# Cross-attentions: the copy of the rows of maxima moves from VectorE to ScalarE

### What does this kernel compute?

```python
qc = _heads(x @ Wcq + bcq)
kc = _heads(cross_input @ Wck + bck)
vc = _heads(cross_input @ Wcv + bcv)
attc = jnp.einsum('bhqd,bhkd->bhqk', qc, kc) * scale
y = y + jnp.einsum('bhqk,bhkd->bhqd', jax.nn.softmax(attc, axis=-1), vc)
```

### Which lines change?

The function that copies the rows is taken out of VectorE's program and put into ScalarE's, with the copy as an activation. VectorE only counts the two ring jobs, ScalarE waits for them, copies and frees them. The place in each engine's step (q = 11) is the same as that of the count before; on ScalarE that is behind the exponential of tile 12.

```diff
@@ ScalarE
+                def place_maxima(slot_q, g):
+
+                    per = HG // ROW_JOBS
+                    for h in range(0, HG, per):
+                        job = ring.take()
+                        act.wait_ge(full[job[0]], filled(job))
+                        nc.scalar.activation(QS[MAX_AT:MAX_AT + 2, slot_q, g if small else 0, h:h + per, :],
+                                              psA[MAX_AT:MAX_AT + 2, job[0], :].rearrange("p (h q) -> p h q", h=per),
+                                              ACT.Copy).then_inc(free[job[0]], 1)
...
                         if q == ROWS_AT and at.next_step:
-                            ring.take(ROW_JOBS)
+                            place_maxima(at.unit(1)[1], (k + 1) % NG)
...
-                ring.take(NM + ROW_JOBS + EARLY + 1)
+                ring.take(NM)
+                place_maxima(0, 0)
+                ring.take(EARLY + 1)
                 exp(0, 0, 0)
@@ VectorE
-                def place_maxima(slot_q, g):
-
-                    per = HG // ROW_JOBS
-                    for h in range(0, HG, per):
-                        job = ring.take()
-                        dve.wait_ge(full[job[0]], filled(job))
-                        nc.vector.tensor_copy(QS[MAX_AT:MAX_AT + 2, slot_q, g if small else 0, h:h + per, :],
-                                              psA[MAX_AT:MAX_AT + 2, job[0], :].rearrange("p (h q) -> p h q", h=per)
-                                              ).then_inc(free[job[0]], 1)
...
                         if at.next_step and q == ROWS_AT:
-                            place_maxima(at.unit(1)[1], (k + 1) % NG)
+                            ring.take(ROW_JOBS)
...
                 part_maxima()
-                place_maxima(0, 0)
+                ring.take(ROW_JOBS)
```

### Where does the old version spend its time?

One profiled execution on the slowest core, in us unless ns is written; L12 is line 12 of the kernel. 1 busy time (PEld: TensorE's weight loads), 2 busy tenths in 40 slices (PEclk: granted clock), 3 DMA queues, 4 the chain that ended last, 5 costly groups with the idle time before them and its releaser, 6 DMA issues. The chain is left out here.

```text
span 5869.3 us, 116457 instructions
## 1 busy us (share of the span) xinstructions
PE 4829.5 (82%) x39915; PEld 3016.9 (51%) x39915; DVE 3892.1 (66%) x8221; ACT 2704.2 (46%) x3488; POOL 1917.0 (33%) x1366
## 2 busy tenths in 40 slices
PE   5985999999999965179985699999999999997432
PEld 4663555555555534156653366555656655554212
DVE  5766777777777846757654566666666666663468
ACT  3442555555555532135442255555555555554220
POOL 1220000000000013334441366656666666664000
PEclk9996999999999977589987699999999999998765
DMA  2112222121212102187730344434434444431000
GB/s 61 60 42 58 54 55 53 49 59 37 72 38 71 33 4 57 34 180 166 164 78 1 86 102 104 103 99 105 103 98 104 102 103 103 104 98 26 4 0 14
DMA packets 318122, 423.14 MB, mean 72 GB/s; under 512 B 95109, under 2 KB 196362, under 8 KB 315530
## 3 DMA queue, kind: packets, MB, share of 16 engines
q1 hardware_dynamic: 316298, 409.38, 28.5%
q10 hardware_dynamic: 1280, 6.56, 0.5%
HBM read 160.55 MB, written 97.80 MB: 44 GB/s over the span
## 5 line engine op out<-in xcount | busy, mean ns | idle before, releaser
L1807 DVE TENSOR_REDUCE c_maxima<-c_psA 128x1 f32<-128x512 f32 (+1 forms) x3328 | 2075.2, 664 | 719.3 <-PE c_psA L1581 670.6
L1446 ACT ACTIVATE YT<-c_psS 128x1024 f32<-128x1024 f32 (+1 forms) x1664 | 1634.2, 1022 | 1294.9 <-PE c_psS L1607 640.1
L1581 PE MATMUL c_psA<-c_KS,c_QS 96*128 96x512 f32 (+1 forms) x4096 | 1251.6, 393 | 117.3 <-DVE c_KP L1784 51.4
L1362 POOL TENSOR_TENSOR c_sums<-c_sums,YT 128x1024 f32<-128x1024 f32 x448 | 1064.2, 2375 | 93.6 <-POOL c_sums L1362 77.2
L1581 PEld LDWEIGHTS c_psA<-c_KS,c_QS 96*128 96x128 f32 x4096 | 662.6, 192 | 543.5 <-issue 260.8
L1624 PE MATMUL c_psO<-YT,XO 128*32 128x256 f32 (+1 forms) x9984 | 770.9, 389 | 2.2 <-ACT YT L1446 1.8
L1611 PE MATMUL c_psS<-c_QS,c_KS 98*128 98x256 f32 (+1 forms) x3328 | 506.2, 290 | 7.9 <-issue 6.8
L1607 PE MATMUL c_psS<-c_QS,c_KS 98*128 98x512 f32 (+1 forms) x1664 | 495.7, 410 | 6.9 <-issue 6.6
L1611 PEld LDWEIGHTS c_psS<-c_QS,c_KS 98*128 98x128 f32 (+1 forms) x3328 | 444.0, 186 | 85.2 <-issue 41.8
L1624 PEld LDWEIGHTS c_psO<-YT,XO 128*32 128x32 f32 (+1 forms) x9984 | 234.4, 108 | 352.0 <-issue 240.5
L879 DVE TENSOR_REDUCE a_neg_max<-a_psA 128x2 f32<-128x512 f32 (+1 forms) x448 | 283.6, 685 | 115.0 <-PE a_psA L677 114.0
(11 more groups left out here) (288 smaller groups left out, 5961.9 us busy)
## 6 DMA issues: line engine op xcount, KB each, us to landing
c_KS<-c_KP SPq DMA_DIRECT2D x1536, 64.0 KB, 2.0
c_KS<-c_KP SPq DMA_DIRECT2D x768, 72.1 KB, 2.1
c_KS<-c_k_parts SPq DMA_DIRECT2D x48, 800.5 KB, 11.1
c_k_parts<-c_KP SPq DMA_DIRECT2D x16, 1601.0 KB
a_KS<-a_k_parts SPq DMA_DIRECT2D x48, 512.0 KB
a_QS<-a_q_parts SPq DMA_DIRECT2D x48, 512.0 KB
c_QS<-c_q_parts SPq DMA_DIRECT2D x192, 128.0 KB
c_q_parts<-c_QP SPq DMA_DIRECT2D x80, 256.0 KB
```

What stands on the lines that cost most here:

```text
L1362: nc.gpsimd.tensor_tensor(sums[:, :, :], before, E[:, (k * KT + q) % ER, :, :], ALU.add).then_inc(added, 1)
L1446: nc.scalar.activation(E[0:n, (k * KT + kt) % ER, :, :], psS[0:n, (k * KT + kt) % SR, :, :], ACT.Exp, scale=scale).then_inc(exped, 1)
L1581: ins = mm(psA[:, slot, j * n:j * n + n], QS[0:MAX_AT, slot_q, g if small else 0, hh, qt * P:qt * P + P], KS[0:MAX_AT, slot_k, g if small ...
L1807: nc.vector.tensor_reduce(maxima[:, qt, heads[0]:heads[0] + len(heads), c], src, AX.X, ALU.max).then_inc(free[job[0]], 1)
```

### How long did it take before?

| what | value |
|---|---|
| time, median of three runs | 5863.87 us (5858.19 to 5867.48) |
| the profiled execution's own time, and its span | 5870.98 us, 5869.3 us |
| TensorE busy (PE) | 4829.5 us, 82% |
| VectorE busy (DVE) | 3892.1 us, 66% |
| ScalarE busy (ACT) | 2704.2 us, 46% |
| GpSimd busy (POOL) | 1917.0 us, 33% |
| copies of the rows on VectorE (line 1825) | 256, 692 ns each in the median |

### What was predicted before the run?

TensorE was taken to bound both cross-attentions; delays of 87 and 115 us, 202 in all, less about a tenth, gave about 186 us more. The forecast was 6050 us, 8 times in 10 between 5985 and 6085.

### What happened to the run time?

The kernel now needs 9.2% more time.

The changed kernel takes 6401.28 us (6390.18 to 6419.18), against 5865.67 us for the kernel before beside it: 1.0918 times, with a 95% interval of 1.0895 to 1.0941. That is 536 us more, where 186 were forecast. The profiled execution of the changed kernel has a span of 6417.5 us, 548 more than that of before.

The account below looks back on a forecast made before the run.

Parts of the forecast that it names:

- TensorE bounds both stages, VectorE's relief buys nothing by itself: Both cross-attentions: TensorE busy 194.76 and 188.66 of 200 us, so VectorE's relief of 1.31 us a step gains nothing.
- VectorE copies at once: Kernel before, first cross-attention: VectorE's copy starts at 1521.53, TensorE's held weight load goes at 1522.28, 0.54 us late.
- The copy begins only when the exponential ends, and the second product waits for it: Step's end, behind exp(12): ScalarE's copy delays TensorE's load by 1.36 us in the first cross-attention, 1.8 in the second.
- The tenth taken off for waits in c1: Second stage: a later TensorE would find waits on key parts and sums over, bringing 202 us to about 186.
- The delay returns at 64 steps each, 202 us in all: Both cross-attentions: 64 x 1.36 = 87 us and 64 x 1.8 = 115 us, as TensorE has no later pause to fill.

### Why the direction held and the size did not

The main cause: ScalarE's program has the two copies behind the exponential of the last key tile, which waits for its scores and then takes 1.02 us. The rows of maxima lie in two of the three PSUM banks that TensorE's products of maxima go round in. The second product behind the rows needs the bank of the first copy, so TensorE pauses 1.5 us in 124 steps, 62 in the first cross-attention (c0) and 62 in the second (c1), 189.3 us in all; these pauses, and the half clock at which TensorE runs after 98 of them, make up the 536 us. With only the order of copies and exponential turned round, ScalarE still copying, the kernel took 5850.03 us against 5872.21 before; with the order as it was and VectorE copying, but only after that exponential, it took 6468.4 us.

- "TensorE bounds both stages, VectorE's relief buys nothing by itself": right but for 22 us. In the changed kernel VectorE's busy time fell by 157 us (3892.1 to 3735.0), and the time it sits idle ahead of its maxima grew from 719.3 to 1372.3 us. With the copies on ScalarE ahead of the exponential VectorE has the same relief, and the time fell by 22 us, in c0 alone.
- "VectorE copies at once": not quite. Its copy began at 1521.53, right behind a reduction of VectorE's own that ended at 1521.49, and TensorE's second product was already held by it. That is where the 22 us came from when the copy went to ScalarE, ahead of the exponential.
- "The copy begins only when the exponential ends, and the second product waits for it": right in c0 to a few hundredths; the weight load went 1.69 us after the exponential's start, where 1.66 had been worked out. There were 62 such pauses in each stage, not 64, of 1.49 us in the mean in c0 and 1.56 in c1. In c1, where the second load's moment before was an estimate, 115 us of pauses were forecast and TensorE's idle time grew by 94.6; in c0 87 were forecast and it grew by 78.0. The tenth taken off for waits in c1 that a later TensorE would find over brought 202 us to 186; measured were 172.6 us in the two stages. The reason given for the tenth did not hold: TensorE's waits for the key parts that VectorE makes in c1 were 50.5 us before and 50.8 after, so it is in part luck that this sum came out near.
- "The delay returns at 64 steps each, 202 us in all": this is the step that failed. It let TensorE's products keep the durations of the kernel before, as if the clock of 1.00 were a given of the stage. Behind the pauses the granted clock falls to 0.50, the lower level of 1.2 GHz, for stretches like 1425 to 1435 us, and the same products then take longer (the pair of score products 1.22 us instead of 0.74). In the profiles TensorE's busy time grew by 377.4 us in the two stages, on top of the 172.6 us of idle time: each microsecond of pause cost 2.2 us more in slow products. When the pauses were filled with 620 repeated products, so that 0.34 us were left of 1.49, the clock was 1.00 in both stages and the kernel took 6069.87 us, 198 over the kernel before: the 186 us that had been forecast are about the cost of the late copy at full clock.
- The trace of the kernel before had a warning. At this place its pauses were short (0.54 us on the weight load in c0) and the clock held, but behind one longer pause of TensorE, of 3.10 us up to 1351.95, it fell:

```profile
1345.00:1350.00 5.00, 3.76 (x27) 1.56 (x24) 4.19 (x7) 2.43 (x3) 0.00 (x0) 1.00 0.02 5
1350.00:1355.00 5.00, 3.05 (x10) 2.02 (x14) 0.51 (x1) 1.79 (x2) 0.00 (x0) 0.59 0.03 8
```

The change made the pauses at this place 1.39 us longer (1.93 instead of 0.54 us on the weight load) on the one engine that sets the time. That a pause of this length is enough no row of the kernel before shows; but the clock was not a given, which calls for a term for it, or for an upper bound with a stage at half clock, and the range up to 6085 us had neither.

The Trainium skill's page "TensorE: Matmul & The Clock Gate", section "A second HAM failure mode: psum-queue depth-cycling", tells of a kernel that cycles through PSUM banks, where short idle times of TensorE between groups of products make its clock swing between the two levels. The trace agrees: TensorE's products of maxima go round in three banks here, windows of 5 us show clocks of 1.00, 0.50 and mixtures, and behind 98 of the 124 waits for a bank the clock was below 1.00.

### What carries over to other kernels?

When an operation moves to a less busy engine, look at its place in that engine's queue, not at the engine's busy share: here one long instruction ahead of it, on an engine busy 46%, cost 9%, and putting the copy ahead of that instruction turned the loss into a gain of 0.3%. When the engine that pauses is TensorE at full clock, a pause has two prices, its own length and the slower products after it; read the granted clock beside busy time at an unchanged count of products. If such a pause can't be taken away, filling it with repeated products can pay: 6401 us became 6070.

### What did the hardware show beyond what was expected?

Pauses of 1.49 us were enough to halve the clock, and not each of them did: after the one that ended at 1398.19 it stayed at 1.00, after the one that ended at 1423.93 it fell to 0.50, in steps that do the same. It fell after 51 of the 62 pauses in c0 and 47 of the 62 in c1. What decides between the two was not tried. Over 124 such pauses the mean clock of c0 came out at 0.87 and that of c1 at 0.92, although c1's pauses are no shorter (96.9 us in all against 92.3). As many pauses in a longer stage, and four falls fewer, are part of that; the rest was not tried.

ScalarE makes one copy of two rows of 512 elements from PSUM in 0.582 us, where VectorE takes 0.692, and two copies behind each other in 1.07 us.
